# Decoder layer: mask turns, expert zeroing and key loads moved between and within two attention stages

**Profile.** One profiled execution on the slowest core, in us unless ns is written; L12 is line 12 of the kernel. 1 busy time (PEld: TensorE's weight loads), 2 busy tenths in 40 slices (PEclk: granted clock), 3 DMA queues, 4 the chain that ended last, 5 costly groups with the idle time before them and its releaser, 6 DMA issues. The chain is left out here.

```text
span 2213.5 us, 28969 instructions
## 1 busy us (share of the span) xinstructions
PE 1742.1 (79%) x9640; PEld 837.7 (38%) x9640; DVE 1454.6 (66%) x3924; ACT 1140.5 (52%) x1434; POOL 826.1 (37%) x542
## 2 busy tenths in 40 slices
PE   5989747878878878888876755999999995299990
PEld 4556522222322232223222332433333324188880
DVE  6232449999999999999984744888898825111112
ACT  1221123878777878787886313666666670022220
POOL 3066042666566656666665521101001001500005
PEclk9999968999999999999998768999999996599995
DMA  5966164223322332232200296000000002155544
GB/s 157 119 224 220 42 212 118 76 76 99 97 72 73 104 92 71 74 106 81 74 25 8 84 136 80 21 18 18 9 18 9 1 2 84 56 182 189 189 142 119
DMA packets 136902, 197.98 MB, mean 89 GB/s; under 512 B 13921, under 2 KB 107497, under 8 KB 136766
## 3 DMA queue, kind: packets, MB, share of 16 engines
q1 hardware_dynamic: 132414, 185.20, 30.7%
q0 software_dynamic: 4352, 11.09, 1.6%
HBM read 157.73 MB, written 39.69 MB: 89 GB/s over the span
## 5 line engine op out<-in xcount | busy, mean ns | idle before, releaser
L590 PE MATMUL pT<-k_mem,qm_mem 115*128 115x400 bf16 (+5 forms) x1106 | 369.6, 350 | 121.7 <-DVE xnT L748 65.9
L615 PE MATMUL pS<-qm_mem,k_mem 115*128 115x512 bf16 (+2 forms) x1472 | 425.1, 368 | 3.2 <-ACT probsT_mem L693 1.1
L703 ACT ACTIVATE probsT_mem<-probsT_mem 128x1024 f32<-128x1024 f32 (+1 forms) x416 | 415.0, 1050 | 0.0
L748 DVE CUSTOM_DVE_ANT_0 pT<-pT,k_mem 128x400 f32<-128x400 f32 (+1 forms) x682 | 390.2, 599 | 28.5 <-PE pT L590 28.1
L630 PE MATMUL pV<-probsT_mem,v_aug 128*17 128x512 f32 (+4 forms) x2944 | 368.9, 573 | 13.6 <-ACT probsT_mem L703 12.2
L886 POOL TENSOR_TENSOR probsT_mem<-probsT_mem,x_mem 128x1024 f32<-128x1024 f32 x128 | 303.1, 2368 | 164.0 <-ACT probsT_mem L691 160.6
L693 ACT ACTIVATE probsT_mem<-pS 128x1024 f32<-128x1024 f32 (+3 forms) x320 | 273.1, 896 | 170.8 <-PE pS L618 88.3
L691 ACT ACTIVATE probsT_mem<-pS 128x1024 f32<-128x1024 f32 (+1 forms) x208 | 213.0, 1024 | 142.0 <-PE pS L615 139.6
L590 PEld LDWEIGHTS pT<-k_mem,qm_mem 115*128 115x128 bf16 x1106 | 100.8, 97 | 430.0 <-DVE xnT L748 209.3
L886 POOL TENSOR_TENSOR probsT_mem<-probsT_mem,xnT 128x1024 f32<-128x1024 f32 (+1 forms) x80 | 189.3, 2367 | 110.6 <-ACT probsT_mem L691 106.1
L590 PE MATMUL pM<-k_mem,qm_mem 115*128 115x400 bf16 (+5 forms) x558 | 195.8, 351 | 41.3 <-DVE xnT L748 34.0
(11 more groups left out here) (222 smaller groups left out, 2362.1 us busy)
## 6 DMA issues: line engine op xcount, KB each, us to landing
k_mem<-in_L_ffn_fc_w SPq DMA_DIRECT2D x32, 1024.0 KB, 8.2
k_mem<-mask SPq DMA_DIRECT2D x64, 400.5 KB, 3.2
k_mem<-mask SPq DMA_DIRECT2D x64, 400.0 KB, 3.2
k_mem<-in_mask_1x1xSxS_fk SPq DMA_DIRECT2D x16, 800.5 KB, 4.5
mask<-k_mem SPq DMA_DIRECT2D x16, 800.5 KB, 4.2
xnT<-mask SPq DMA_DIRECT2D x48, 256.0 KB, 3.0
qm_mem<-cq_parts SPq DMA_DIRECT2D x112, 64.0 KB, 2.9
k_mem<-fk_parts SPq DMA_DIRECT2D x28, 256.0 KB, 16.8
```

What stands on the lines that cost most here:

```text
L590: pe.matmul(y_bank(k)[:, 0:w], st.q[0:CROWS, n % 3, r, tq * P:(tq + 1) * P], st.keys[0:CROWS, GH * g + r, start:start + w], start=True, st ...
L615: mm = pe.matmul(pS[0:rows, r, 0:QB - off], st.keys[0:CROWS, GH * g + r, kt * P:kt * P + rows], st.q[0:CROWS, n % 3, r, off:QB], start=Tru ...
L703: act.activation(out, out, ACT.Exp, scale=-1.0).then_inc(st.probs, 1)
L748: dve.tensor_tensor_reduce(scores, scores, mask, 1.0, FAR, ALU.add, ALU.min, out)\
```

**Timings so far.**

| | before |
|---|---|
| time, median of 3 runs | 2217.58 us (2214.72 to 2221.38) |
| the profiled execution's own time | 2215.19 us |
| its span in the profile | 2213.5 us |
| mean granted TensorE clock | 0.927 |
| TensorE matmuls busy | 1742.1 us (79%) |
| VectorE busy | 1454.6 us (66%) |
| ScalarE busy | 1140.5 us (52%) |
| GpSimd busy | 826.1 us (37%) |
| DMA | 197.98 MB, mean 89 GB/s |

**Computes.**

```python
def reference(x, ctx_1024, mask, ...):            # x 2048 x 256, ctx 1601 x 256, mask 2048 x 1601
    # A: causal attention, one head of 256
    x = x + attn(layernorm(x), Wk, Wq, Wv)
    # B: cross attention, 16 heads of 16, a mask value for every query and key
    logits = qh @ kh.T / sqrt(16) + mask * -1e9
    x = x + softmax(logits) @ vh @ Wo + bo
    # C: causal attention, 16 heads of 16, inside the third part
    h = layernorm(x)
    hidden = h + softmax(where(causal, q @ k.T, neg)) @ v @ o_w + o_b
    # experts: 16 of them, top 2 for each token, 256 slots each
    xt = layernorm(hidden)
    xin = einsum('tec,td->ecd', dispatch, xt)      # slots with no token are zero
    eout = 0.8 * (gelu(xin @ fc1_w + fc1_b) @ fc2_w + fc2_b)
    return x + hidden + einsum('tec,ecd->td', combine, eout)
```

**Modification.** The turns of the first 13 mask tiles stood among the early scores of B, one after every fourth; now the first two stand there, after 32 and 48 scores, and the others one in each of the first 11 chunks. Every turn of a chunk moves from the chunk's end to just behind its first half. The zeros and the three weights are no longer issued before B but in its third block, at the step of chunk 26's values. In C, the key loads are cut by group of four heads too: each block's own keys are issued directly ahead of its queries, and TensorE waits for them in the first query tile of each block.

```diff
--- before.py
+++ after.py
@@ -455,6 +455,8 @@
                 return n[0] - 1 if n else None
 
             def turn_in(self, slot):
+                if self.masked and slot < KC - 2:
+                    return slot + 2
                 n, kt = self.chunk(max(slot - 3, 0))
                 if self.masked and slot >= 3 and BLOCKS[n][1] == NG - 1 and BLOCKS[n][0] < NQB - 1:
                     return KC * (BLOCKS[n][0] + 1) + kt
@@ -475,6 +477,8 @@
             def steps(self, slot):
                 yield from (("score", item) for item in self.quarter(slot, 0))
                 yield "chunk", 0
+                if self.turn_in(slot) is not None:
+                    yield "turn", self.turn_in(slot)
                 if self.masked and slot:
                     yield "probs", slot - 1
                 yield from (("score", item) for item in self.quarter(slot, 1))
@@ -485,8 +489,6 @@
                 if self.shifts_in(slot) is not None:
                     yield "shifts", self.shifts_in(slot)
                 yield from (("score", item) for item in self.quarter(slot, 3))
-                if self.turn_in(slot) is not None:
-                    yield "turn", self.turn_in(slot)
                 at = 1 if self.causal_keys else 3
                 if self.finished(slot, at) is not None:
                     yield "heads", self.finished(slot, at)
@@ -497,8 +499,8 @@
 
             def program(self):
                 for k, item in enumerate(self.early):
-                    if self.masked and k % 4 == 3 and k // 4 < KC:
-                        yield 0, "turn", k // 4
+                    if self.masked and k in (32, 48):
+                        yield 0, "turn", k // 16 - 2
                     yield 0, "score", item
                 yield 0, "shifts", 0
                 for slot in range(self.chunks):
@@ -584,8 +586,8 @@
                     if st.first_item(what):
                         pe.wait_ge(st.q_in[n % 3], 16 * CTERM * (n // 3 + 1))
                         pe.wait_ge(st.shift_clear, n + 1)
-                    if st.causal_keys and g == 0 and (tq, c, r) == (0, qb, 0):
-                        pe.wait_ge(c_keys_in[qb], 16 * CTERM)
+                    if st.causal_keys and (tq, c, r) == (0, qb, 0):
+                        pe.wait_ge(c_keys_in[g], 16 * CTERM * (qb + 1))
                     k = y_claim(pe, st, y)
                     pe.matmul(y_bank(k)[:, 0:w], st.q[0:CROWS, n % 3, r, tq * P:(tq + 1) * P],
                               st.keys[0:CROWS, GH * g + r, start:start + w], start=True, stop=True)\
@@ -943,13 +945,11 @@
 
         def causal_sync(sp):
             keys_minus_one(sp, C)
-            load_keys(sp, C, fk_parts, 0, QB, c_keys_in[0])
-            for n in range(3):
-                load_q(sp, C, fq_parts, n)
-            for c in range(1, NQB):
-                load_keys(sp, C, fk_parts, c * QB, QB, c_keys_in[c])
-            for n in range(3, len(BLOCKS)):
-                sp.wait_ge(C.scores, 2 * C.first[n - 2])
+            for n in range(len(BLOCKS)):
+                qb, g = BLOCKS[n]
+                load_keys(sp, C, fk_parts, qb * QB, QB, c_keys_in[g], GH * g, GH)
+                if n >= 3:
+                    sp.wait_ge(C.scores, 2 * C.first[n - 2])
                 load_q(sp, C, fq_parts, n)
 
         def load_mask(sp, u, half):
@@ -975,6 +975,11 @@
                     if c % 2 and r == GH - 1 and u + 2 < TQ * len(BLOCKS):
                         wait_item(sp, st, what)
                         load_mask(sp, u + 2, c // 2)
+                if kind == "values" and what == 2 * KC:
+                    zeros = causal[:, 0:2 * D].bitcast(F32).unsqueeze(1).to_broadcast([P, SLOTS // P, D])
+                    sp.dma_start(slots_in.rearrange("(p s) d -> p s d", p=P), zeros).then_inc(zero_out, 16)
+                    for i, n in ((1, "L0_ffn_k_w"), (0, "L0_ffn_q_w"), (2, "L0_ffn_v_w")):
+                        sp.dma_start(w_sb[:, i, :, :], a[n].rearrange("(b p) o -> p b o", p=P)).then_inc(fw_in, 16)
                 if kind == "turn" and what + 2 < KC * NQB:
                     sp.wait_ge(st.y_full, st.y_at["turn", what] + 1)
                     load_stage(sp, what + 2)
@@ -987,11 +992,11 @@
         def part_row(n):
             return n * DH if n * DH < SHIFT_AT else n * DH + SHIFTS
 
-        def load_keys(eng, st, parts, start, width, signal):
+        def load_keys(eng, st, parts, start, width, signal, head=0, heads=NH):
             for n, part in enumerate(CK_PART):
-                eng.dma_start(st.keys[part_row(n):part_row(n) + DH, :, start:start + width],
-                              parts[part, :, start:start + width].rearrange("(h d) t -> d h t", d=DH))\
-                   .then_inc(signal, 16)
+                eng.dma_start(st.keys[part_row(n):part_row(n) + DH, head:head + heads, start:start + width],
+                              parts[part, head * DH:(head + heads) * DH, start:start + width]
+                              .rearrange("(h d) t -> d h t", d=DH)).then_inc(signal, 16)
 
         def load_q(sp, st, parts, n):
             qb, g = BLOCKS[n]
@@ -1450,11 +1455,7 @@
             sp.wait_ge(part_mm, N_CK + N_CQ)
             for j in range(2):
                 load_stage(sp, j)
-            for i, n in ((1, "L0_ffn_k_w"), (0, "L0_ffn_q_w"), (2, "L0_ffn_v_w")):
-                sp.dma_start(w_sb[:, i, :, :], a[n].rearrange("(b p) o -> p b o", p=P)).then_inc(fw_in, 16)
             sp.wait_ge(causal_ready, 2)
-            zeros = causal[:, 0:2 * D].bitcast(F32).unsqueeze(1).to_broadcast([P, SLOTS // P, D])
-            sp.dma_start(slots_in.rearrange("(p s) d -> p s d", p=P), zeros).then_inc(zero_out, 16)
             wait_parts(sp, N_CK + N_CQ)
             cross_sync(sp)
```

**Estimate beforehand.** The prediction took VectorE to bound both attention stages in the steady state, with the gains at their starts. Minus 10 (cross stage, net), minus 13 and minus 18 (causal waits) made minus 41 us: 2176 us, 80% range 2161 to 2194.

**After the run.** New time over old: 0.9767, so faster.

The changed kernel takes 2167.25 us (median of 4 runs, 2165.99 to 2167.89) against 2218.9 us before (4 runs, 2214.72 to 2221.38): ratio 0.9767, 95% interval 0.9752 to 0.9783, so 2.2 to 2.5% faster. The profiled execution has a span of 2165.8 us against 2213.5: 47.7 us less. All that follows divides up these 47.7 us; the medians differ by 51.65 us, as the profiled execution of before was one of its quicker ones (2215.19 us).

What follows compares the result with a forecast made beforehand.

Steps and rivals of the forecast that it cites:

- The start of the cross stage: First 40 us of the cross stage: about 19 of VectorE's 20.6 idle us come back with two early turns and transfers gone.
- Given back: Cross stage: a loss of 5 us for moved turns plus 4 us for zeros with weights, leaving net minus 10.
- eleven turns inside chunks: Cross stage: eleven turns moved into VectorE-bound chunks cost about 5 us over some 44 us.
- the burst of zeros and weights in the third block: Cross stage, third block: near 5 MB fill the queues for about 16 us; 4 us allowed as cost.
- The first causal wait: Causal stage's start, TensorE waiting for queries: with a quarter of the keys first, minus 13 us.
- its second reason: Causal stage's start: less traffic stands ahead of the queries, beside issue ending about 7 us sooner; together minus 13 us.
- The second causal wait: Causal stage, fourth block's queries behind 21 further key loads: nearly all the wait goes, 2 us left, minus 18 us.
- The slower case: Cross stage: turns and zeros starve mask rows and matmul stream, costing over 45 us extra, about 2226 us; slower given 0.02.
- A reading on which no term rests: Both attention stages with heads: VectorE bounds the steady state, working 19.97 of 20 us in a typical cross stretch.

**Why the prediction was right, and which step of it missed.**

The forecast was 2176 us, 41 us less, in the range 2161 to 2194; the time is 2167.25 us, and the two profiled executions differ by 47.7 us. The direction and both places of the gain held. One term, what the change would give back, was far too big, and one reason given for another term was not the true one. The saving came out 6.7 us larger than forecast, and that term alone was 6.7 us too big. The other terms missed by 0.8, 1.6 and 1.9 us and the start of the stage by 1.2, and it is luck that these nearly cancel.

**The main cause** is that loads wanted at once no longer stand in the load queue behind transfers wanted much later. With the causal stage's key and query loads put back alone the kernel took 2199.83 us against 2167.25, so 32.6 us, about two thirds, is there; the other 18 us is at the start of the cross stage, where the place of the mask turns counts beside the queue. At both places TensorE and VectorE had stood idle while the DMA engines were busy with transfers wanted later.

**The start of the cross stage: 19 us back was forecast, 19.8 came.** From the first score to the first chunk copy the kernel before took 67.5 us, the changed one 47.7. In the first 40 us, by which the forecast went, VectorE's idle time fell from 20.6 to 3.1 us. Two causes overlapped. With only the turns put back among the early scores the stretch took 58.2 us: TensorE then waits 8.5 us in the first turn, behind the first three scores, because it comes there at 301.4 us and the tile is issued only at 305.1, and eleven more turns run there. With only the zeros and weights put back it took 54.7 us: no turn waits, but VectorE waits 7.7 us for mask rows behind the burst. Moving the zeros and weights alone thus gains 9.3 us and moving the turns alone 12.8, which sums to more than 19.8, so each takes part of the same idle time.

**Given back: 9 us was forecast, 2.3 came, and not for the reasons given.** This is the step that missed. The forecast allowed 5 us for eleven turns inside chunks, read from a stretch with turns in which VectorE worked 17.20 of 20 us, against 19.97 in one without (over 44 us this difference makes 2.77 x 2.2 = 6.1 us, not 5). With and without the eleven turns the stretch from first to last chunk copy took 826.0 and 825.9 us, so the dip is not the turns' cost. TensorE's timeline of the kernel before shows what the 20 us really hold, one turn (L598) and then the end of a query range, with its heads turned (L647, L655) and projected (L665):

```profile
582.32 0.62 PE L598 MATMUL pM<-ident,xnT 128*65 128x128 f32 x4 [0.45 <-DVE xnT L748]
586.20 0.63 PE L647 MATMUL pM<-ident,qm_mem 128*128 128x128 f32 x4 [0.45 <-DVE xnT L748]
590.53 0.63 PE L655 MATMUL pM<-ident,h_mem 128*128 128x128 f32 x4 [0.91 <-DVE xnT L748]
...
594.94 3.69 PE L665 MATMUL pT<-w_sb,h_mem 128*128 128x256 f32 x16 [0.46 <-DVE xnT L748]
```

In stretches of 5 us of the kernel before, VectorE (the third busy time, behind TensorE and its weight loads) works all of the two that hold a turn, at 578.43 and 582.32 us, and falls to 2.78 us during the projection:

```profile
575.00:580.00 5.00, 4.54 (x29) 1.88 (x28) 5.00 (x16) 4.72 (x7) 3.27 (x3) 1.00 0.45 122
580.00:585.00 5.00, 4.55 (x32) 1.40 (x29) 5.00 (x14) 4.63 (x6) 3.92 (x3) 1.00 0.65 175
...
595.00:600.00 5.00, 5.00 (x27) 3.62 (x31) 2.78 (x8) 0.96 (x2) 0.91 (x1) 1.00 0.00 0
```

The reading took another event's dip for the turns'. The forecast further allowed 4 us for the burst of zeros and weights in the third block, 16 us of full queues less 12 us by which, as it reckoned, mask rows are ordered ahead. The zeros land 15.7 us after their issue, as forecast, and the DMA engines are 0.97 busy, but VectorE still works 19.96 of 20 us and waits for no load between 455 and 520 us; the mask rows issued behind the burst landed in 3.1 to 5.7 us. With the burst back at the start the stretch took 826.4 us, so in the third block it costs nothing measurable.

What the 2.3 us are stays open. In all five kernels with changes the stretch took 825.9 to 826.4 us, against 823.7 before. Most of it stands at the first chunk copy of the second block, which came 50.1 us after that of the first before (367.3 to 417.4), 51.8 us in the changed kernel (348.7 to 400.5) and 51.9 us with the turns back among the early scores (358.4 to 410.3). In that last kernel the first block holds no turn, as before, so turns inside chunks do not explain it.

**The first causal wait: 13 us was forecast, 11.4 came, by another way.** The forecast had the issue of the keys 7 us shorter with a quarter of the bytes. It takes 9.45 us for seven narrow loads, against 9.94 for seven wide ones, and with wide pieces in the new order the second piece's seven loads were issued in 3.37 us, so the issue time does not follow the bytes. What shrank is the time to land: before, the first score came 16.3 us after the first query load was issued (1292.14 to 1308.44), and now 5.5 us after (1275.24 to 1280.69), because less traffic stands in the queue, which the forecast had as its second reason. With wide pieces in the new order the wait was 17.3 us, so this term is width alone.

**The second causal wait: 18 us was forecast, 19.9 came.** The fourth block's queries stood behind 21 wide key loads, in the kernel before:

```profile
1303.55 38.42 SPq L992 DMA_DIRECT2D k_mem<-fk_parts  x21
...
1359.72 0.29 PE L590 MATMUL pT<-k_mem,qm_mem 115*128 115x128 bf16 x1 [19.94 <-DMA qm_mem<-fq_parts]
```

With wide pieces, each issued only ahead of the block that needs it, the wait was gone, but 6.79 us appeared at the fifth block, behind the next wide piece. Order gave 13.7 us of this term and width 6.2.

The queue is told of by the Trainium skill too: in "DMA: Bandwidth & Descriptors", section "Queues, rings and completion order", it says that on each DMA engine descriptors are consumed in ring order, though a later one may finish its write before an earlier one. The waits above agree: before, the first nine query loads of the causal stage, issued behind the wide key loads, landed 9.6 to 13.1 us after their issue, and the first seven of the changed kernel, behind narrow ones, 2.2 to 2.4 us. The same page, under "Latency and other measured facts", puts the fixed cost of a transfer at about 2 us; those 2.2 to 2.4 us, for loads of 64 KB, are near it.

**What didn't happen.** The slower case, 2226 us, had turns and burst starve the matmul stream over several blocks. No later block shows it: the whole stretch of chunks grew by 2.3 us.

**A reading on which no term rests.** The prediction has both stages bound by VectorE in the steady state. Its row is of the cross stage; in the causal stage of the kernel before it is TensorE that has no idle time (20.00 of 20 us, VectorE 16.71):

```profile
1580.00:1600.00 20.00, 20.00 (x121) 6.59 (x122) 16.71 (x39) 14.21 (x16) 0.00 (x0) 1.00 0.01 5
```

**What to carry to other kernels.**

Read the load queue as a line in which each load waits for all that stand ahead, and sort it by the time of need: a transfer that nothing wants soon belongs in a stretch where the DMA engines are mostly idle (0.33 busy just ahead of the burst here) and the stage runs from buffers, and there it may be free, as 5 MB were here. Cut the load that opens a stage to what its first block needs, in order first and then in width. When a dip in an engine's busy time coincides with an event, look for a second event in the same stretch before the dip is priced as the first one's cost.

**What the runs showed of the hardware that was not expected.**

The wide and the narrow key loads move the same bytes in elements of the same 1 KB, but occupy the DMA engines very differently. A stretch of the wide loads before, and one of the narrow loads after (from and to in us, length, then busy us of TensorE, its weight loads, VectorE, ScalarE and GpSimd, the granted TensorE clock, the DMA share and GB/s):

```profile
1320.00:1324.00 4.00, 3.49 (x18) 1.60 (x16) 1.25 (x4) 2.46 (x4) 0.00 (x0) 0.50 1.17 119
```

```profile
1282.00:1286.00 4.00, 3.88 (x11) 0.98 (x10) 4.00 (x19) 0.00 (x0) 0.00 (x0) 0.50 0.54 139
```

119 GB/s with the engines full, 139 GB/s with them half busy: the narrow stream is held by its issue (seven loads of 64 KB in 3.24 us are 142 GB/s), the wide one by the engines. A full share is no fixed rate: from 1301 to 1309 us of the kernel before, where by their landing times most of the 21 query loads of 64 KB arrive, the share is 1.16 too and the rate 175 and 185 GB/s. Beside them the wide key loads are slower for each byte; why, these runs don't tell.

The granted TensorE clock was 0.50 (1.2 GHz) from 300 to 340 us in the changed kernel, with TensorE 18.17 and 18.89 of 20 us busy; before, it reached 1.00 (2.4 GHz) from 330 to 350 us, where TensorE was 7.6 of 10 us busy. It cost little, as VectorE sets the pace there: it still worked 19.22 of 20 us at the lower clock (320 to 340 us).

The spread of the kernel before goes with the mean granted clock. Of its seven runs beside the experiments, the three at 0.926 or 0.927 took 2211.46 to 2215.08 us, the four at 0.921 or 0.922 took 2218.01 to 2223.33 us. The profiled execution of before was at 0.927, like all four runs of the changed kernel, which may be why the medians differ by 4 us more than the profiled executions. Which stretch of the kernel loses the clock in the four is not known.
